# A one-core transformer layer: six key chunks of the first unit's maxima taken during projection, and three last stages joined into one

## The chip, the cores and the metric

The kernel runs on one core of a Trainium2 chip. A core has five engines that run their own programs: TensorE (PE, matmuls), VectorE (DVE), ScalarE (ACT), GpSimd (POOL) and SyncE (SP, which here only issues transfers). They meet at semaphores, and each takes its instructions strictly in program order. The time is that of the device from the first to the last instruction, in microseconds; lower is better.

## The reference

One pre-norm transformer layer on 4096 tokens of width 256, in float32:

```python
x = x + attn(layernorm(x), W_qkv, W_out)      # 16 heads of 16, causal with ALiBi:
#   softmax over k >= q of (q.k / 4 - slope * |q - k|), then @ v, then @ W_out
x = x + moe(layernorm(x), ...)
#   router: 64 experts in 8 groups, top 4 groups, top 8 experts per token, weights scaled by 2.5
#   each expert: silu(x w1') * (x w3') w2', capacity 256; plus one shared expert
```

In this reference a query attends to itself and to *later* keys (the mask leaves out keys before the query), so the first block of queries sees all keys.

## The kernel before

Tokens go in 8 blocks (`NB`) of 512 (`QB`), a block in 4 tiles (`TB`) of 128 rows. There are 4 groups of 4 heads (`HJ`), and a *unit* is one block of queries with one group of heads: 32 units. Unit 0 has 8 key chunks of 512 keys, the last units have one.

**project** (a piece of its own with a border at its end): per block b, DVE normalises block b+1 (`bn_stats`, `bn_aggr`, a root on ACT (`root_of`), a reciprocal, four normalisations), PE makes the transposed projections of Q and K in `MC` = 4 parts of 512 columns, each into a bank of its own (`banks`), ACT copies each part into `whole`, DVE masks its high bits into `parts[:, m, 0]`, POOL subtracts to get the low bits, SP stores both (`qk_parts`). PE also turns block b+1 (`turn_block`) and makes V, which DVE copies (`vpad`, L597) and SP stores (L444). Blocks 2 to 5 run in a hardware loop (`Fori`).

**attend_and_route** (second piece): every unit needs, before its softmax, the maximum of the scores of each query row. For unit 0 this is a lead of its own (the loops at L1045 and L1485): PE scores pairs of tiles of 128 queries by 512 keys into the two banks of `pair`, DVE takes the maxima (L1251 for the diagonal chunk with the mask `diagonal`, L1492 for the seven others), 128 tiles in 64 pairs. Then `split_top(0)` and `top_rows(0)` turn the maxima into rows that `keep_top(0)` on SP (L832) writes into the queries; the first real scores (L918) wait for that. SP's queue in this piece is a list written out by hand: constants, the queries and 8 key chunks of unit 0 (8 transfers a chunk, L815 and L817), constants again (L841 to L848), the queries of unit 1, three more chunks, six values, the queries of units 2 and 3, and then `keep_top(0)`. Later units' maxima go through the banks of `ring` (L895, L1260) between the steps of the unit before. After each block the output projection, router and shared expert of that block run as *ticks* on DVE and *fills* on PE between the steps. POOL adds x (`add_x`; for the last block DVE, L1327), adds up counts, and scatters each token's row into its experts' slots by 32 indirect transfers a block (L1210). The row index is one buffer, which waits for all scatters of the block before.

**experts** (third piece): SP loads slots and weights, PE turns, multiplies, ACT and DVE gate, POOL adds each expert's rows into one of two accumulators in memory by indirect transfers (L1658; expert e into `acc[e % 2]`). **add_up** (fourth piece): SP loads `acc0` and ACT `acc1` block by block, DVE adds, SP stores the result.

Of the kernel before, what the change touches and what calls it, by code (L numbers as in the profile page):

```python
# [292 lines left out]
K_KEPT = 11  # L293


def build(nc, x, w_qkv, w_out, gate_w, e_bias, w_packed, s_gate, s_up, s_down,
# [15 lines left out]
    with ExitStack() as kernel_scope:  # L312
# [13 lines left out]
        with ExitStack() as before_weights:  # L326
            keys = sb(before_weights, "keys", [P, K_KEPT, 2, QB], F32R)
            probs = sb(before_weights, "probs", [P, PROBS, HJ, QB])
            queries = sb(before_weights, "queries", [P, QUERIES_KEPT, 2, QB], F32R)
        weights = sb(kernel_scope, "weights", [P, W_KEPT, W_ROW])  # L330
        w_in = [sem(kernel_scope, f"w_in{n}") for n in range(W_KEPT)]
        with ExitStack() as layer_scope:
# [4 lines left out]
            with ExitStack() as scope:  # L337
                project(nc, scope, sb, sem, x, w_qkv, gate_w, s_gate, s_up, s_down, c_ident, c_q_rows, c_k_rows,
                        q_rows_d, k_rows_d, qk_d, v_d, pair, single, mix, misc, ident, g_t, sg_t, su_t, sd_t)
            with ExitStack() as scope:  # L340
                attend_and_route(nc, scope, sb, sem, x, w_out, e_bias, q_rows_d, k_rows_d, c_masks, c_diagonal, c_eye, c_before,
                                 c_tri, c_slot, c_ids, c_spare, qk_d, v_d, slots_d, acc_d,
                                 pair, ring, mix, ident, g_t, sg_t, su_t, sd_t, keys, probs, queries, weights, w_in, w_packed)
        with ExitStack() as scope:
            experts(nc, scope, sb, sem, w_packed, w_in, slots_d, acc_d, pair, ring, ident, weights)
        with ExitStack() as scope:
            add_up(nc, scope, sb, sem, acc_d, out)
# [15 lines left out]
def project(nc, scope, sb, sem, x, w_qkv, gate_w, s_gate, s_up, s_down, c_ident, c_q_rows, c_k_rows,  # L363
                        q_rows_d, k_rows_d, qk_d, v_d, pair, single, mix, misc, ident, g_t, sg_t, su_t, sd_t):
# [18 lines left out]
    banks = [single[0], single[1], mix, misc]  # L383
# [19 lines left out]
    rows_copied = sem(scope, "rows_copied")  # L403
    qk_stored = [sem(scope, f"qk_stored{m}") for m in range(MC)]
# [5 lines left out]
    def blocks(eng, body):  # L410

        body(0, 0, 0)
        body(1, 1, 0)
        with eng.Fori(1, NB // 2 - 1) as r:
            for half in range(2):
                body(2 * r + half, half, r)
        body(NB - 2, 0, NB // 2 - 1)
        body(NB - 1, 1, NB // 2 - 1)
# [5 lines left out]
    with nc.Block() as block:  # L424
        @block.sync
        def _(sp):
# [23 lines left out]

            sp.dma_start(q_rows_d, c_q_rows).then_inc(rows_copied, 16)
            sp.dma_start(k_rows_d, c_k_rows).then_inc(rows_copied, 16)
            for b in range(2):
                load(b + 2, b)
                body(b, b, 0)
            with sp.Fori(1, NB // 2 - 1) as r:
                for half in range(2):
                    load(2 * r + half + 2, half)
                    body(2 * r + half, half, r)
            for b in (NB - 2, NB - 1):  # L460
                body(b, b % 2, b // 2)
            for m in range(MC):
                sp.wait_ge(qk_stored[m], 16 * NB)
# [18 lines left out]
        def _(pe):  # L482
# [24 lines left out]

            def body(b, half, r):
                wait(pe, xt_copied, b + 1)
                for m in range(MC):  # L510
                    wait(pe, whole_done, MC * (b - 1) + m + 1)
                    for c in range(DC):
                        last = nc.tensor.matmul(banks[m][:], wq[:, c, m * P:(m + 1) * P], xn_t[:, half, c, :],
                                                start=(c == 0), stop=(c == DC - 1))
                    last.then_inc(qk_ready, 1)
                if follows(b):
                    turn_block(b + 1, 1 - half)
                wait(pe, v_copied, b)
# [4 lines left out]
                last.then_inc(v_ready, 1)  # L523
# [4 lines left out]
        def _(act):  # L528
# [19 lines left out]
            def body(b, half, r):  # L548
                if follows(b):
                    root_of(b + 1)  # L550
                for m in range(MC):
# [4 lines left out]
                    nc.scalar.activation(whole[:, m], banks[m][:], ACT.Copy, scale=scale).then_inc(whole_done, 1)  # L556
# [6 lines left out]
        def _(dve):  # L563
            dve.wait_ge(vpad_set, 4)

            def normalize(b, half, r):
                wait(dve, x_in[half], 16 * r + 16)
                for n in range(TB):
                    nc.vector.bn_stats(stats[:, n, :], xin[:, half, n, :]).then_inc(stats_done, 1)
# [1152 lines left out]
```

## Time and profile before

| | |
|---|---|
| runs | 2353.66 us median of 3 (2341.85 to 2357.69) |
| profiled execution | 2346.77 us, span 2345.0 us |
| mean granted clock of TensorE | 0.94 |
| busy: PE, DVE, ACT, POOL | 88%, 72%, 56%, 26% |

The page has a row of shares per engine, slices of the span, the costliest groups of instructions and the transfers. A timeline row gives the start, the length, the engine (with a q where its queue issues a transfer), the line in the code, the operation with what it writes and reads, how many were merged, and in brackets the idle time before it with what ended that. The clock is given as a share of 2.4 GHz: 1.00 is that level, 0.50 is 1.2 GHz.

### The profile page before, as it was taken

To read this page: it belongs to the slowest core of one execution; us is meant where nothing else is said; L and a number is where in the kernel's file an instruction comes from. 1 tells how busy PE (TensorE), PEld (TensorE's weight loads), DVE (VectorE), ACT (ScalarE), POOL (GpSimd) and SP (SyncE) were. 2 spreads that over 40 slices of the span, in tenths; PEclk is the share of its full clock that TensorE was granted. 3 is DMA by queue.
4 is the path that set the end of the run, shared out by engine and by line. 5 is a ranking of instruction groups with operands and counts; after the bars stand their busy time and mean duration, and the time that the engine had idled before them with its cause. 6 is when DMAs were issued, how large, how long until landed. Compare 5 with 4: busy or idle time off the path is not lost. (4 is left out here: it accounts for less than half of the span.)

```text
span 2345.0 us, 43472 instructions
## 1 busy us (share of the span) xinstructions
PE 2066.5 (88%) x16414; PEld 1027.0 (44%) x16414; DVE 1693.4 (72%) x3908; ACT 1314.0 (56%) x1640; POOL 600.8 (26%) x587
## 2 busy tenths in 40 slices
PE   6958999999999999999999999999999984387780
PEld 4513344334444444444444444444445553365660
DVE  3578999998999878978888888878877754122221
ACT  2202777877777777766767676666665641122230
POOL 2400111112000023000330023005023346566773
PEclk9955999999999999989999999999999987699995
DMA  6853344445222234222322233223232106299987
GB/s 211 319 120 94 124 143 136 133 145 164 71 60 68 71 98 120 67 55 70 100 74 65 56 98 79 55 76 89 62 93 49 49 19 234 73 221 217 178 152 244
DMA packets 212911, 266.89 MB, mean 114 GB/s; under 512 B 38147, under 2 KB 135085, under 8 KB 212689
## 3 DMA queue, kind: packets, MB, share of 16 engines
q1 hardware_dynamic: 171584, 200.36, 29.8%
q0 software_dynamic: 39440, 59.06, 10.8%
q10 hardware_dynamic: 1680, 4.72, 0.5%
q8 instruction: 130, 2.13, 0.4%
q14 instruction: 77, 0.62, 0.1%
HBM read 177.19 MB, written 119.72 MB: 127 GB/s over the span
## 5 line engine op out<-in xcount | busy, mean ns | idle before, releaser
L1099 ACT ACTIVATE probs<-pair 128x1024 f32<-128x1024 f32 (+3 forms) x1152 | 1094.8, 955 | 309.7 <-PE pair L918 227.2
L1260 DVE TENSOR_REDUCE maxima<-ring 128x1 f32<-128x512 f32 x1680 | 1061.8, 683 | 144.1 <-PE ring L895 140.7
L934 PE MATMUL mix<-probs,vals 128*32 128x256 f32 (+3 forms) x8192 | 675.0, 401 | 0.6 <-ACT probs L1099 0.4
L895 PE MATMUL ring<-keys,queries 50*128 50x512 f32 (+3 forms) x2176 | 646.5, 481 | 29.2 <-DVE maxima L1260 15.0
L918 PE MATMUL pair<-queries,keys 58*128 58x512 f32 (+3 forms) x2304 | 558.9, 409 | 7.5 <-ACT gate_up L1140 4.0
L895 PEld LDWEIGHTS ring<-keys,queries 50*128 50x128 f32 x2176 | 264.7, 186 | 514.6 <-DVE maxima L1260 310.8
L1251 DVE CUSTOM_DVE_ANT_0 ring<-ring,diagonal 128x512 f32<-128x512 f32 x496 | 234.4, 513 | 97.8 <-PE ring L895 96.5
L934 PEld LDWEIGHTS mix<-probs,vals 128*32 128x32 f32 x8192 | 163.0, 108 | 309.5 <-issue 207.4
L1210 POOL DMA_INDIRECT slots<-rows,index x256 | 250.9, 980 | 163.1 <-DVE index L1463 88.1
L918 PEld LDWEIGHTS pair<-queries,keys 58*128 58x128 f32 x2304 | 259.4, 188 | 58.8 <-issue 34.0
L1658 POOL DMA_INDIRECT acc<-ye,slot_n x128 | 197.2, 1541 | 90.8 <-ACT ye L1616 65.1
L1224 POOL TENSOR_TENSOR total_in<-total,chosen 128x64 f32<-128x64 f32 x8 | 3.0, 374 | 835.5 <-DVE chosen L1426 835.5
L1631 DVE COPY slot_t<-pair 128x512 f32<-128x512 f32 x64 | 44.2, 691 | 126.5 <-PE pair L1566 126.5
L1578 PE MATMUL pair<-slot_t,weights 128*128 128x256 f32 x512 | 124.9, 388 | 0.0
L1566 PE MATMUL pair<-ident,slot_n 128*128 128x128 f32 x256 | 42.3, 290 | 91.1 <-DMA slot_n<-slots 90.9
L1185 POOL DMA_DIRECT2D slots<-empty x64 | 34.6, 541 | 326.9 <-PE pair L918 244.9
L1616 ACT ACTIVATE ye<-ring,slot_n 128x256 f32<-128x256 f32 x128 | 53.7, 471 | 91.4 <-DMA acc<-ye,slot_n 83.4
L1638 DVE TENSOR_TENSOR xhid<-pair,xsilu 128x256 f32<-128x256 f32 x64 | 27.2, 424 | 101.0 <-ACT xsilu L1608 99.1
L1578 PEld LDWEIGHTS pair<-slot_t,weights 128*128 128x128 f32 x512 | 94.7, 195 | 11.1 <-issue 0.4
L1107 ACT COPY top_out<-pair 8x512 f32<-8x512 f32 x32 | 18.4, 576 | 125.6 <-PE pair L970 125.6
L895 PE MATMUL pair<-keys,queries 50*128 50x512 f32 (+3 forms) x128 | 49.0, 767 | 38.9 <-DVE maxima L1492 18.7
L1608 ACT ACTIVATE xsilu<-pair 128x256 f32<-128x256 f32 x64 | 24.6, 384 | 99.7 <-PE pair L1578 99.7
(154 smaller groups left out, 1573.2 us busy)
## 6 DMA issues: line engine op xcount, KB each, us to landing
keys<-qk_parts SPq DMA_DIRECT2D x864, 64.0 KB
vals<-v_padded SPq DMA_DIRECT2D x144, 256.0 KB, 2.9
weights<-in_experts SPq DMA_DIRECT2D x64, 384.0 KB, 6.7
slots<-empty POOLq DMA_DIRECT2D x64, 324.0 KB, 2.8
slot_n<-slots SPq DMA_DIRECT2D x64, 324.0 KB, 3.6
qk_parts<-parts SPq DMA_DIRECT2D x32, 512.0 KB, 2.8
queries<-qk_parts SPq DMA_DIRECT2D x192, 64.0 KB
v_padded<-vpad SPq DMA_DIRECT2D x8, 1024.0 KB, 5.0
```

The lines of the kernel that those rows point to most:

```text
L895: return nc.tensor.matmul(into[:, 0:QB - hidden], queries[rows, u % QUERIES_KEPT, l, n * P:(n + 1) * P], keys[rows, (chunks_before[u] + r) ...
L918: last = nc.tensor.matmul(into[:, a, 0:n], keys[rows, at, l, k % TB * P:(k % TB + 1) * P], queries[rows, u % QUERIES_KEPT, l, 0:n], start= ...
L934: last = nc.tensor.matmul(mix[VW * j:VW * (j + 1), first:end], vals[:, at, k % TB, VW * j:VW * (j + 1)], probs[:, i % PROBS, j, first:end] ...
L1099: nc.scalar.activation(probs[:, i % PROBS, 2 * l:2 * l + 2, 0:n], pair_of(("scores", u, i, l))[:, :, 0:n], ACT.Exp).then_inc(pair_taken, 1)
L1210: nc.gpsimd.indirect_dma_start(slots_d, bass.IndirectOffsetOnAxis(ap=index8[:, n, k:k + 1], axis=0), rows[:, b % 2, n, :], None, bounds_ch ...
L1251: return nc.vector.tensor_tensor_reduce(scores, scores, diagonal[:, 0:width], 1.0, LOWEST, ALU.add, ALU.max, maxima[:, n, j:j + 1, 0])
L1260: nc.vector.tensor_reduce(maxima[:, n, j:j + 1, r], tile_bank(v, t)[:, 0:QB - hidden], AX.X, ALU.max).then_inc(tiles_maxed, 1)
L1566: last = nc.tensor.transpose(pair[e % 2][:, 0, c * CAP + s * P:c * CAP + (s + 1) * P], slot_n[:, e % LOADS, s, c * P:(c + 1) * P], ident[:])
L1578: last = nc.tensor.matmul(pair[e % 2][:, 1, k * CAP:(k + 1) * CAP], weights[:, e % W_KEPT, first:first + FE], slot_t[:, e % 2, c, :], star ...
L1616: nc.scalar.activation(ye[:, e % 4, s, :], ring[:, e % 2, s * D:(s + 1) * D], ACT.Copy, scale=slot_n[:, e % LOADS, s, W_COL + e:W_COL + e ...
L1631: nc.vector.tensor_copy(slot_t[:, e % 2].rearrange("p c s -> p (c s)"), pair[e % 2][:, 0, :]).then_inc(slot_copied, 1)
L1658: nc.gpsimd.indirect_dma_start(acc_d[a], bass.IndirectOffsetOnAxis(ap=slot_n[:, e % LOADS, s, ID_COL:ID_COL + 1].bitcast(I32), axis=0), ye ...
```

## The change

`LEAD_CHUNKS` = 6 of unit 0's 8 key chunks get their maxima in the project stage: from block 2 on, block b scores the 16 tiles of chunk b - 2, alternately in the banks `mix` and `misc`, and DVE takes the maxima between its own steps. The projections have two banks in place of four. SP loads the queries of unit 0 and each chunk after the V store of the following block; the attention piece starts with the two chunks that are left and no longer loads the eight. The loops over blocks are unrolled. `Experts` holds the former third and fourth pieces and is called from within the second, so their borders are replaced by waits. The x of the last block is loaded by POOL ahead of block 6's scatters into a free half of `attended`. The core of the diff:

```diff
+LEAD_CHUNKS = NB - 2
+LEAD_TILES = LEAD_CHUNKS * TB * HJ
 def project(...)
-    banks = [single[0], single[1], mix, misc]
+    banks = [single[0], single[1]]
+    lead_banks = [mix, misc]
     def blocks(eng, body):
-        body(0, 0, 0)
-        body(1, 1, 0)
-        with eng.Fori(1, NB // 2 - 1) as r:
...
+        for b in range(NB):
+            body(b, b % 2, b // 2)
+    def lead_tile(b, t):
+        return b - 2, t // HJ, t % HJ, t // HJ * P if b == 2 else 0
 SP
+            def load_lead(c):
+                if c == 0:
+                    sp.wait_ge(rows_copied, 32)
+                for m in range(MC):
+                    sp.wait_ge(qk_stored[m], 16 * (c + 1))
+                for a in range(2):
+                    if c == 0:
...                        (four query loads)
+                    for n, part in enumerate(K_PART):
+                        sp.dma_start(k_to[...], k_rows[part, 0, a, :, :, bass.ts(c, QB)]).then_inc(k_in[c], 16)
+                    sp.dma_start(k_to[...], k_places[a, :, :, bass.ts(c, QB)]).then_inc(k_in[c], 16)
+            for b in range(NB):
+                if b + 2 < NB:
+                    load(b + 2, b % 2)
                 body(b, b % 2, b // 2)
+                if b:
+                    load_lead(b - 1)
+            load_lead(NB - 1)
 PE
+            def score_lead(b, t):
+                if b < 2:
+                    return
+                r, n, j, hidden = lead_tile(b, t)
+                if t == 0:
+                    pe.wait_ge(k_in[r], 16 * 2 * (len(K_PART) + 1))
...
+                count = TB * HJ * r + t
+                if count >= 2:
+                    pe.wait_ge(lead_maxed, count - 1)
+                nc.tensor.matmul(lead_bank(b, t)[:, 0:QB - hidden], queries[...], keys[...]).then_inc(lead_scored, 1)
             def body(b, half, r):
                 wait(pe, xt_copied, b + 1)
                 for m in range(MC):
-                    wait(pe, whole_done, MC * (b - 1) + m + 1)
+                    wait(pe, whole_done, MC * b + m - 1)
                     for c in range(DC):
...
+                        score_lead(b, DC * m + c)
                 if follows(b):
                     turn_block(b + 1, 1 - half)
+                for t in range(8, 10):
+                    score_lead(b, t)
                 wait(pe, v_copied, b)
                 for n in range(TB):
...
+                    score_lead(b, 10 + n)
+                for t in range(14, 16):
+                    score_lead(b, t)
 DVE
+            def body(b, half, r):
                 for n in range(TB):
+                    if follows(b):
+                        take_stats(b + 1, 1 - half, n)
+                    max_lead(b, n)
                 if follows(b):
+                    take_variance(b + 1)
+                max_lead(b, 4)
+                if follows(b):
+                    invert_root(b + 1)
+                max_lead(b, 5)
+                for n in range(TB):
+                    if follows(b):
+                        normalize(b + 1, 1 - half, n)
+                    if n % 2:
+                        max_lead(b, 6 + n // 2)
                 for m in range(MC):
                     wait(dve, whole_done, n + 1)
...                        (mask out the high bits)
+                    max_lead(b, 8 + m)
+                max_lead(b, 12)
+                max_lead(b, 13)
                 wait(dve, v_ready, b + 1)
...                        (copy V)
+                max_lead(b, 14)
+                max_lead(b, 15)
 def attend_and_route(...)                  SP
-            load_queries(0)
-            for c in range(n_chunks(0)):
-                load_keys(*chunks[c])
...
+            sp.wait_ge(total_done, TB * NB)
+            sp.wait_ge(base_out, 16 * (NB - 1))
+            sp.wait_ge(last_base_out, 16)
+            sp.wait_ge(scattered, 16 * TB * TOPK * NB)
+            later.sync(sp)
 PE and DVE
-            for t in range(0, n_tiles(0), 2):
+            for t in range(LEAD_TILES, n_tiles(0), 2):
 POOL
+            def load_last_x():
+                for n in range(2):
+                    taken_by_act(pool, (NB - 2, "heads", n))
+                pool.dma_start(attended[:, NB % 2], tile_rows(x, NB - 1)).then_inc(x_tile_in, 16)
...
                 pool.wait_ge(chosen_done, b + 1)
+                if b == NB - 2:
+                    load_last_x()
...
-                if b < NB - 1:
+                if b < NB - 2:
                     load_x(b + 1)
 class Experts: def sync(self, sp)
+        sp.wait_ge(self.out_ready, E)
+        sp.wait_ge(self.added[0], 16 * CC * E // NACC)
+        for b in range(NB):
+            sp.dma_start(self.sum_in[:, b, 0], self.accs[0][b]).then_inc(self.came[b], 16)
 def scalar(self, act)
+        act.wait_ge(self.added[1], 16 * CC * E // NACC)
+        for b in range(NB):
+            act.dma_start(self.sum_in[:, b, 1], self.accs[1][b]).then_inc(self.came[b], 16)
```

## Rows read from the trace of the kernel before

**Rows 1.** Busy time by stretch: length, each engine (instructions), granted clock, transfers' share, GB/s.

```profile
23.46:116.20 92.74, 91.43 (x312) 55.29 (x312) 51.95 (x129) 26.49 (x46) 42.68 (x32) 1.00 0.81 289
121.11:204.35 83.24, 49.77 (x131) 19.12 (x131) 70.91 (x89) 0.00 (x0) 2.35 (x7) 0.50 0.55 118
```

**Rows 2.** Timeline of DVE in the project stage, block 1 to 2, and block 7's V copy.

```profile
49.77 1.40 DVE L569 BATCH_NORM_STATS2 stats<-xin 128x6 f32<-128x256 f32 x4
...
52.27 1.38 DVE L580 TENSOR_SCALAR xn<-xin,meanvar,rstd 128x256 f32<-128x256 f32 x4
53.56 0.75 DVE L592 TENSOR_SCALAR parts<-whole 128x512 int32<-128x512 int32 x2
54.49 1.23 DVE L592 TENSOR_SCALAR parts<-whole 128x512 int32<-128x512 int32 x1 [0.17 <-ACT whole L556]
...
114.93 1.22 DVE L597 COPY vpad<-pair 128x1024 f32<-128x1024 f32 x1 [2.40 <-PE pair L521]
```

**Rows 3.** SP's queue in the attention stage, and the V store's row among the page's transfers.

```profile
125.85 1.24 SPq L815 DMA_DIRECT2D keys<-qk_parts  x3
...
158.55 1.48 SPq L841 DMA_DIRECT2D keys<-k_rows  x4
...
192.84 0.28 SPq L806 DMA_DIRECT2D queries<-q_rows  x1
207.63 1.52 SPq L832 DMA_DIRECT2D queries<-top_out  x2
...
v_padded<-vpad SPq DMA_DIRECT2D x8, 1024.0 KB, 5.0
```

**Rows 4.** Timeline of PE in the attention stage: the first lead tiles and the first real scores.

```profile
131.53 1.22 PE L895 MATMUL pair<-keys,queries 50*128 50x512 f32 x4 [16.64 <-DMA keys<-k_rows]
...
213.46 1.08 PE L918 MATMUL pair<-queries,keys 58*128 58x512 f32 x2
```

**Rows 5.** Timeline of PE, ACT and POOL in one block of the project stage.

```profile
59.63 3.60 PE L513 MATMUL ring<-xn_t,wq 128*128 128x512 f32 x8
63.08 1.08 ACT L556 ACTIVATE whole<-ring 128x512 f32<-128x512 f32 x2
65.18 5.42 POOL L477 TENSOR_TENSOR parts<-whole,parts 128x512 f32<-128x512 f32 x4 [5.69 <-DVE parts L592]
```

**Rows 6.** Timeline of DVE: single reduces of a later unit, back to back.

```profile
213.69 4.87 DVE L1260 TENSOR_REDUCE maxima<-ring 128x1 f32<-128x512 f32 x8
```

**Rows 7.** Busy time by stretch, as in rows 1, around two turns of the clock.

```profile
1940.00:1944.00 4.00, 0.59 (x3) 0.18 (x1) 0.00 (x0) 0.59 (x1) 3.09 (x4) 0.92 1.04 390
...
2028.00:2032.00 4.00, 2.16 (x9) 1.64 (x10) 0.81 (x2) 0.30 (x1) 0.00 (x0) 0.50 0.97 323
2032.00:2036.00 4.00, 4.00 (x13) 3.17 (x14) 0.57 (x1) 0.39 (x1) 0.00 (x0) 0.56 0.87 337
```

**Rows 8.** Timeline of all engines around the last block, the slot loads and the last sums.

```profile
1940.62 0.59 ACT L1130 COPY x<-pair 128x512 f32<-128x512 f32 x1 [1.14 <-PE pair L985]
...
1947.43 1.29 DVE L1327 TENSOR_TENSOR x<-x,x_tile 128x512 f32<-128x512 f32 x2 [12.08 <-DMA x_tile<-in_L_attn_x]
...
1970.42 0.97 POOL L1210 DMA_INDIRECT slots<-rows,index  x1 [0.30 <-issue]
...
1979.11 0.99 POOL L1210 DMA_INDIRECT slots<-rows,index  x1 [5.36 <-DVE index L1463]
...
2019.05 0.97 POOL L1210 DMA_INDIRECT slots<-rows,index  x1 [0.30 <-issue]
2027.01 3.85 SPq L1546 DMA_DIRECT2D slot_n<-slots  x8
...
2306.46 1.54 POOL L1658 DMA_INDIRECT acc<-ye,slot_n  x1 [0.30 <-issue]
2311.92 3.98 SPq L1679 DMA_DIRECT2D sum_in<-acc  x8
```

More of the change, by code:

```diff
@@ L329, in build @@
             queries = sb(before_weights, "queries", [P, QUERIES_KEPT, 2, QB], F32R)
+        with ExitStack() as before_weights:
+            sum_in = sb(before_weights, "sum_in", [P, NB, NACC, TB, D])
         weights = sb(kernel_scope, "weights", [P, W_KEPT, W_ROW])
+        diagonal = sb(kernel_scope, "diagonal", [P, QB])
+        maxima = sb(kernel_scope, "maxima", [P, TB, HJ, NB])
+        k_in = [sem(kernel_scope, f"k_in{n}") for n in range(K_KEPT)]
+        q_in = [sem(kernel_scope, f"q_in{n}") for n in range(QUERIES_KEPT)]
+        diagonal_in = sem(kernel_scope, "diagonal_in")
         w_in = [sem(kernel_scope, f"w_in{n}") for n in range(W_KEPT)]
@@ L451, in _ @@
+            sp.dma_start(diagonal[:], c_diagonal).then_inc(diagonal_in, 16)
             sp.dma_start(q_rows_d, c_q_rows).then_inc(rows_copied, 16)
             sp.dma_start(k_rows_d, c_k_rows).then_inc(rows_copied, 16)
[L453 to L459, printed above, removed]
@@ L506, in _ @@
             turn_block(0, 0)
+            def score_lead(b, t):
[4 more added lines that the diff above has]
+                    pe.wait_ge(k_in[r], 16 * 2 * (len(K_PART) + 1))
+                    if b == 2:
+                        pe.wait_ge(q_in[0], 16 * 2 * (len(Q_PART) + 1))
+                count = TB * HJ * r + t
+                if count >= 2:
+                    pe.wait_ge(lead_maxed, count - 1)
+                rows = slice(j % 2 * HALF, j % 2 * HALF + TOP_ROW)
+                nc.tensor.matmul(lead_bank(b, t)[:, 0:QB - hidden], queries[rows, 0, j // 2, n * P:(n + 1) * P],
+                                 keys[rows, r, j // 2, hidden:QB], start=True, stop=True).then_inc(lead_scored, 1)
             def body(b, half, r):
@@ L564, in _, with max_lead, take_stats, take_variance @@
             dve.wait_ge(vpad_set, 4)
[L566 to L569, printed above, removed]
+            def max_lead(b, t):
+                if b < 2:
+                    return
+                r, n, j, hidden = lead_tile(b, t)
+                if b == 2 and t == 0:
+                    dve.wait_ge(diagonal_in, 16)
+                dve.wait_ge(lead_scored, TB * HJ * r + t + 1)
+                scores = lead_bank(b, t)[:, 0:QB - hidden]
+                if b == 2:
+                    nc.vector.tensor_tensor_reduce(scores, scores, diagonal[:, 0:QB - hidden], 1.0, LOWEST, ALU.add,
+                                                   ALU.max, maxima[:, n, j:j + 1, 0]).then_inc(lead_maxed, 1)
+                else:
+                    nc.vector.tensor_reduce(maxima[:, n, j:j + 1, r], scores, AX.X, ALU.max).then_inc(lead_maxed, 1)
+            def take_stats(b, half, n):
+                if n == 0:
+                    wait(dve, x_in[half], 16 * (b // 2) + 16)
+                nc.vector.bn_stats(stats[:, n, :], xin[:, half, n, :]).then_inc(stats_done, 1)
+            def take_variance(b):
                 for n in range(TB):
@@ L1089, in _ @@
                     fill(b, kind, n)
+            later.tensor(pe)
         @block.scalar
@@ L1666, in add_up @@
[L1666 to L1694 removed]
+            later.vector(dve)
```

397 lines of the change are left out of this document (201 added, 196 removed).

## The prediction

> **What bounds the kernel now.** I read the busy time by stage first, then the timelines of the engines in the stages that the change touches, SP's queue, the granted clock, and the end. In the project stage TensorE is busy 91.43 of 92.74 us and VectorE 51.95 [rows 1]: PE sets the pace, and DVE has room. In the first unit's maxima VectorE is busy 70.91 of 83.24 us, PE waits for it at half clock, and ACT does nothing [rows 1]. So the idea, maxima moved into DVE's room, is read straight from the page. Whether it pays hangs on what the moved tiles wait for in the project stage, where every engine takes its work in program order.
>
> **The project stage.** Before, the copy of V of block 1 ended near 49.8 and that of block 7 at 116.15 [rows 2]: 66.3 us for six blocks, 11.05 each. Call V the end of a block's V copy. The new blocks 2 to 7 hold 16 score tiles each; I follow one from V to V.
>
> The wait at the first tile. `score_lead(b, 0)` waits for chunk b-2, whose eight loads stand in SP's queue behind the V store of block b-1, so behind V itself. A load costs SP 0.41 us of issue (1.24 for three), a chunk 4.09 (eight chunks from 125.85 to 158.55) [rows 3]. From the first issue of a chunk to the first matmul on it took 5.68 us (125.85 to 131.53) [rows 3, 4]. With the store's issue and five waits before it, I put 0.7: S0 starts at V + 6.4. In between DVE has only two tiles and one statistics of the old order (1.6 us by the rows below); the rest is idle, and PE stands at S0 with all its project matmuls queued behind. For block 2 the eight query loads come too: another 3.4 (by SP's issue of 0.41 each), S0 at V + 9.8. The x loads that now stand behind a chunk on SP are used a block later and cost nothing.
>
> The Trainium skill (DMA: Bandwidth & Descriptors, Queues, rings and completion order) says that SP's transfers share one ring on each engine and are taken in ring order. By that the chunk would also stand behind the 1 MB store of V, which lands in 5.0 us [rows 3]; S0 would be at about V + 7, and the six blocks 4 us longer. No row before has a store right ahead of a chunk, so this stays outside the sum.
>
> S0 to the end of the fourth maximum. Between tiles PE has one projection of 0.86 us (eight instructions 3.60, two each) [rows 5]. A 512-wide reduce costs DVE 0.61 (eight in 4.87) [rows 6]; a tile costs PE 0.40 at half clock (four in 1.22 while it stood at 0.50, less for those that overlap) [rows 4], so by estimate 0.23 at full clock. After PE's last work at 1940.6 the clock fell to 1.2 GHz at 1943.4 (0.92 of that window), and it rose to 2.4 GHz at 2035.5, 5.7 us after PE had begun at 2029.8 [rows 7]. PE's idle of 6.4 us per block is longer than that 2.8, so I take a first stretch at half clock: S0, then 1.72 + 0.40 per tile until 5.6, and S3 ends at 6.2, its maximum at 7.0. At full clock it would be 4.3.
>
> The root. ACT's program has `root_of(b+1)` ahead of `whole(0)`, and the variance now comes after the fourth maximum. With two banks instead of four, PE's third projection waits for `whole(0)`. Aggregate, variance, root and reciprocal took 1.1 from 51.2 to 52.27 [rows 2]; 0.9 of it, a copy of 0.54 (1.08 for two) [rows 5], projection 0.86, tile 0.23, two handovers of 0.1 and the maximum 0.61 make 3.4: fifth maximum at 10.4. Three more tiles and the four normalisations (1.38 [rows 2]) take 3.65, so 14.05.
>
> The split. Alone, two mask-outs took 0.75; the one under POOL's subtraction took 1.23 [rows 2], POOL's four took 5.42 [rows 5]. Now a maximum lies between them, so each next one meets the subtraction before it: 0.43, then three of 1.36 (a quarter of 5.42) + 0.37 (half of 0.75) with a little for the handover, 1.77 (the maxima between are inside), three further maxima 1.83, the V copy 1.23: 8.8. V comes 22.85 after S0, and the block takes 29.25 us. At full clock throughout it is 20.15 + 6.4 = 26.55. At half clock throughout PE is the bound: about 30 + 6.4 = 36.3.
>
> Block 2 has the diagonal's shorter tiles (I put 1.2 less for them) but the longer wait: 31.5 (28.8, 39.7). Block 7 has no next block to normalise: 26.55 (23.9, 31.8). Six blocks: 31.5 + 4 x 29.25 + 26.55 = 175, against 66.3: **+108.7 us** (full clock 158.9, +92.6; half clock 216.7, +150). After the last V SP still issues two chunks, 8.2, before the stage can end, which costs 9.6 from V in place of the 4.96 of before (116.15 to about 121.1 [rows 1, 2]): **+4.7**.
>
> **What is removed.** Call A the start of the attention stage. PE and DVE have 16 of 64 pairs of tiles left: a quarter of the 83.24 us [rows 1] less the diagonal, 21, done by A + 25 with the top rows. But SP's queue now sets the end. It still has all issues from 158.55 to 193.12 [rows 3], 34.6 us, and two loads ahead: 35.5, and `keep_top(0)` comes behind them. Before, it was issued at 207.63, A + 86.5, and the first real scores started at 213.46, A + 92.35 [rows 3, 4]. Now they start between 38.0 (second issue 0.77, a small landing near 1.8) and 41.3 (the 5.83 of before). I take the earlier, since the tiles that filled the 5.83 are done while SP issues: **-54** (51 to 54.3).
>
> **The end.** The add of the last x started at 1947.43 and waited for its load; ACT's last copy ended at 1941.21 [rows 8]. With x there (POOL issues that load some 20 us earlier, ahead of the weights' burst, in a gap before block 6's scatters), the second add ends 6.8 sooner. The last scatters start at 1979.11; they can't gain all of it, since the index buffer waits for the scatters of block 6 (the last from 1970.42 [rows 8]), one issue earlier now, plus landing: start near 1973.7, **-5.4** (4 to 6.8). From the last scatter's end, 2020.02, to the slot loads 7.0 passed; from the last add's end, 2308.0, to the sum loads 3.9 [rows 8]. Both hold a landing and a piece's border; without border at most the 3.9 is left: **-3.7** (3.1 to 6). The sum loads of `acc0` wait only for its own last add, two issues earlier, and lose the border: 5.2 sooner, those of `acc1` 1.5; all share the DMA engines: **-4.5** (1.5 to 5.2). Unrolled loops, shared scopes and the early table load I cost at nothing: PE was busy 99% of the project stage [rows 1], so no loop turn stood out.
>
> **Sum.** 108.7 + 4.7 - 54 - 5.4 - 3.7 - 4.5 = +45.8. The profiled execution is 2346.8 us (span 2345.0), the median of the runs shown 2353.7, 0.3% above it. **Forecast 2393 us, slower by 2%.**
>
> **Rivals.** *Full clock:* PE's 6.4 us of idle do not bring the clock down, or it is back at once. For it: the windows of 1940 to 1944 and 2028 to 2036 are only two cases [rows 7]. 92.6 in place of 108.7: 2376.
>
> *Half clock throughout:* with the root's second gap of 2.3 us right after the slow stretch, the clock never rises within a block. For it: in the first unit's maxima PE was busy 49.77 of 83.24 us and stayed at 0.50 throughout [rows 1]. +150 gives 2434. The Trainium skill (TensorE: Matmul & The Clock Gate, Loop structure matters more than you think) warns of just this form, a wait for a transfer ahead of each group of matmuls, which then run cold; how far is for the trace.
>
> *Faster:* the key loads turn out hidden, because S0 is not reached before they land; then DVE alone sets the block. Its old work is 51.95 over eight blocks and a little, 6.4, and 16 reduces are 9.8: 16.2 (block 2 13.8, block 7 12.9), together 91.5, +25.2 in place of 108.7: 2309. It decides once the six blocks average under 21.5 us, where the other terms' -62.9 is spent. Against it: V is also where SP is released, and DVE has 1.6 us of work between V and the first moved tile. *Half hidden:* two of the three losses (wait, root, split) are smaller than reckoned, blocks of 21 to 25: 2345 to 2368.
>
> *The end brings nothing:* the x load or the border are replaced by another wait; +13.6 on any case, which only widens it.
>
> **Chances.** Forecast 0.48 (2375 to 2410 with its small terms), full clock 0.17, half clock 0.12, hidden 0.10, half hidden 0.13. A measurement of this kernel tells about 1%, 23.5 us, from no change: below 2323 is the hidden case with a little of the next, 0.11; 2323 to 2370 the half hidden and a third of the full-clock case, 0.19; above it 0.70. The range of 2355 to 2436 leaves out the hidden case, the lower part of the half hidden one and the upper end of the half-clock one, 0.2 in all.
>
> **What would show it.** The V copies of blocks 2 to 7 lie 26 to 32 us apart, not 11. In each block PE stands idle some 6 us at the first `lead_scored` tile, released by the `keys` load, with the clock at 0.5 just after it. DVE waits about 2 us at the fifth maximum for PE, PE for `whole`. The mask-outs last over 1 us. After A the `top_out` loads are issued at A + 35, right behind the last queries. DVE's last x add follows ACT's copy at once; no gap over 4 us lies between scatters and slot loads. The forecast is wrong if the block period stays below 21.5 us.

## The result, and the profile after

| | before | after |
|---|---|---|
| median of the runs | 2347.97 us (4 runs) | 2442.22 us (4 runs) |
| ratio, 95% interval | 1 | 1.0391 (1.0343 to 1.0438) |
| profiled execution, span | 2346.77, 2345.0 | 2442.1, 2440.0 |
| mean granted clock | 0.94 | 0.92 |

Slower by 3.9%. The direction was forecast (2393 us, +2%), the size was not: 2442 lies 6 us above the range. The two profiled spans differ by 95.0 us; cut at the same points as in the prediction, from [rows 1 to 4] and [rows 8] and the rows below, the difference falls into these terms:

| term | forecast | measured |
|---|---|---|
| up to block 1's V copy (unrolled, more loads) | 0 | +1.1 |
| six blocks of the project stage, V to V | +108.7 | **+153.4** |
| end of the stage | +4.7 | +5.8 |
| stage start to first real scores | -54 | **-54.3** |
| first real scores to the weight loads | 0 | +6.1 |
| x loaded early | -5.4 | -5.7 |
| scatters' start to slot loads (no border) | -3.7 | -5.4 |
| slot loads to last add | 0 | -3.0 |
| last sums | -4.5 | -3.0 |
| sum | +45.8 | +95.0 |

The end and the lead came out nearly as reckoned. The miss is the project stage. Busy time by stretch of the kernel after, one row per block 2 to 7 from V copy to V copy (length, PE, PEld, DVE, ACT, POOL with their instructions, granted clock, transfers' share, GB/s), which answers to [rows 1]:

```profile
50.97:89.36 38.39, 25.15 (x56) 10.38 (x56) 15.13 (x48) 3.39 (x6) 5.07 (x4) 0.69 0.32 106
89.36:124.25 34.89, 24.91 (x57) 9.90 (x56) 16.95 (x39) 3.39 (x6) 5.06 (x4) 0.76 0.37 128
124.25:164.39 40.14, 29.43 (x58) 11.28 (x56) 17.64 (x36) 3.39 (x6) 5.06 (x4) 0.66 0.30 104
164.39:199.10 34.71, 25.30 (x58) 9.90 (x56) 17.71 (x36) 3.39 (x6) 5.07 (x4) 0.75 0.33 116
199.10:237.40 38.30, 28.55 (x58) 10.82 (x56) 17.70 (x36) 3.39 (x6) 5.07 (x4) 0.64 0.26 93
237.40:270.70 33.30, 24.79 (x48) 9.05 (x46) 14.93 (x22) 2.39 (x4) 5.06 (x4) 0.74 0.30 105
```

A block takes 33 to 40 us in place of 11.05, at a mean clock of 0.64 to 0.76 where it was 1.00, and no engine is busy for three quarters of it. The timeline of the block from 124.25 to 164.39 shows what it waits for (start, length, engine, line, operation, in brackets the idle time before it and its end):

```profile
124.33 0.36 SPq L460 DMA_DIRECT2D v_padded<-vpad  x1
124.87 2.58 SPq L486 DMA_DIRECT2D keys<-qk_parts  x3
...
130.40 0.59 SPq L488 DMA_DIRECT2D keys<-k_rows  x1
...
132.63 0.79 PE L558 MATMUL mix<-keys,queries 50*128 50x512 f32 x1 [7.91 <-DMA keys<-k_rows]
133.35 2.07 PE L566 MATMUL ring<-xn_t,wq 128*128 128x512 f32 x2
...
135.35 0.79 PE L558 MATMUL ring<-keys,queries 50*128 50x512 f32 x1
...
142.97 0.20 ACT L599 ACTIVATE std<-var_eps 128x4 f32<-128x4 f32 x1 [25.91 <-DVE var_eps L652]
143.08 1.07 ACT L617 ACTIVATE whole<-ring 128x512 f32<-128x512 f32 x2
143.72 2.07 PE L566 MATMUL ring<-xn_t,wq 128*128 128x512 f32 x2 [2.12 <-ACT whole L617]
...
146.55 0.69 DVE L640 TENSOR_REDUCE maxima<-mix 128x1 f32<-128x512 f32 x1 [3.61 <-PE mix L558]
```

This is the longest of the six blocks. The order is the forecast one: the keys are issued behind the V store, PE stands 7.91 us at the first tile, ACT's `root_of` holds `whole` (25.91 us of waiting for the variance), and that holds PE's third projection for another 2.12. What differs is the speed of the work behind these waits: a projection half and a tile follow at 2.72 us a pair (132.63 to 135.35). TensorE's clock in windows of 2 us of the same block (length, PE busy, clock, transfers' share, GB/s):

```profile
126.00:128.00 2.00, 0.00 (x0) 1.00 1.02 341
128.00:130.00 2.00, 0.00 (x0) 0.56 0.68 179
...
132.00:134.00 2.00, 1.37 (x2) 0.50 0.71 232
...
142.00:144.00 2.00, 0.28 (x1) 0.50 0.01 4
...
154.00:156.00 2.00, 2.00 (x9) 0.61 0.00 0
156.00:158.00 2.00, 2.00 (x10) 1.00 0.00 0
```

The clock fell to 1.2 GHz while PE waited for the keys and was back at 2.4 GHz only near 155.6, 23 us after the first tile; the gap at the root lies inside this stretch. The block from 199.10 has the same form. In the three others that have a gap at the root, the clock came back 5 to 8 us after the first tile and fell once more at the root, as here in the block from 164.39 (PE idle from 180.23 to 182.22):

```profile
180.00:182.00 2.00, 0.23 (x1) 0.00 (x0) 1.15 (x6) 0.52 (x2) 0.00 (x0) 1.00 0.00 0
182.00:184.00 2.00, 1.77 (x3) 0.58 (x3) 0.00 (x0) 0.66 (x2) 0.00 (x0) 0.71 0.00 0
184.00:186.00 2.00, 2.00 (x3) 0.50 (x2) 0.78 (x2) 0.00 (x0) 0.00 (x0) 0.50 0.00 0
```

Behind the first tile the six blocks ran 15, 11, 23, 11, 20 and 13 us at 1.2 GHz. From the attention stage on, the timeline of after that answers to [rows 3, 4, 8]:

```profile
281.47 0.37 SPq L887 DMA_DIRECT2D masks<-c_masks  x1
...
315.90 0.28 SPq L905 DMA_DIRECT2D queries<-q_rows  x1
316.23 1.52 SPq L931 DMA_DIRECT2D queries<-top_out  x2
...
319.55 0.80 PE L1019 MATMUL pair<-queries,keys 58*128 58x512 f32 x2 [5.63 <-DMA queries<-top_out]
...
2052.77 0.59 ACT L1232 COPY x<-pair 128x512 f32<-128x512 f32 x1 [1.14 <-PE pair L1086]
2053.39 0.69 DVE L1438 TENSOR_TENSOR x<-x,attended 128x512 f32<-128x512 f32 x1 [0.96 <-ACT x L1232]
...
2125.88 0.97 POOL L1318 DMA_INDIRECT slots<-rows,index  x1 [0.31 <-issue]
2128.03 4.13 SPq L1662 DMA_DIRECT2D slot_n<-slots  x8
```

`keep_top` goes out 34.8 us after the stage's start, right behind the last queries, and the first real scores 38.1 after it. The last x add follows ACT's copy at once. From the last scatter's end to the slot loads pass 1.2 us where it was 7.0.

### The profile page after: what moved, and what is told of

Read it like the earlier page. It is cut to its first block, busy times and chain, and to the rows that moved or that the text cites. A ratio compares the mean times of both kernels' runs of the same rounds, so it can differ in the third digit from the quotient of the medians.

```text
span 2440.0 us, 43283 instructions
## 1 busy us (share of the span) xinstructions
PE 2133.1 (87%) x16414; PEld 1040.3 (43%) x16414; DVE 1702.5 (70%) x3948; ACT 1314.1 (54%) x1640; POOL 599.4 (25%) x587
## 4 chain that ended last, share of the span: by engine, by line
PE 55%; DVE 14%; DMA 8%; issue 5%; POOL 4%; SPq 1%; ACT 1%; ACTq 0%; POOLq 0%
PE mix L1035 19%; PE ring L996 16%; DVE maxima L1371 11%; PE pair L1019 9%; PE pair L1086 5%; DMA acc<-ye,slot_n 5%; POOL slots L1318 2%; POOL acc L1795 1%; DMA slot_n<-slots 1%; PE pair L1071 1%; PE pair L1704 1%; DVE ring L1362 1%; DMA sum_in<-acc 1%; PE pair L1092 1%; PE pair L1081 1%
## 5 line engine op out<-in xcount | busy, mean ns | idle before, releaser
L566 PE MATMUL ring<-xn_t,wq 128*128 128x512 f32 x128 | 101.5, 904 | 11.7 <-ACT whole L617 10.6
L514 POOL TENSOR_TENSOR parts<-whole,parts 128x512 f32<-128x512 f32 x32 | 40.7, 1275 | 225.5 <-DVE parts L692 225.5
```

The lines of the kernel that those rows point to most:

```text
L566: last = nc.tensor.matmul(banks[m % 2][:], wq[:, c, m * P:(m + 1) * P], xn_t[:, half, c, :], start=(c == 0), stop=(c == DC - 1))
```

## The experiments

The theory after the result: the wait for the keys costs its 8 us a block and, through the clock, about as much again; the gap at the root keeps the clock down. Rivals: the wait alone; the tiles' own work; SP's queue. All ratios below are to the kernel before on the same chip. The third to fifth columns are from each profiled execution: the six blocks from V to V, stage start to first real scores, and from there to the weight loads ("middle").

| kernel | median us, ratio (95%) | six blocks | to scores | middle |
|---|---|---|---|---|
| before | 2347.97 | 66.3 | 92.35 | 1719.2 |
| after | 2442.22, 1.0391 (1.0343 to 1.0438) | 219.7 | 38.1 | 1725.2 |
| keys early | 2366.51, 1.0077 (1.0036 to 1.0118) | 152.5 | 38.2 | 1735.0 |
| root late | 2420.16, 1.0328 (1.0277 to 1.0379) | 195.2 | 38.1 | 1726.7 |
| both | 2345.96, 0.9988 (0.9965 to 1.0011) | 137.4 | 37.6 | 1725.0 |
| warm wait | 2417.79, 1.0311 (1.0255 to 1.0366) | 202.5 | 37.6 | 1724.1 |
| both, pairs | 2344.91, 0.9957 (0.9927 to 0.9988) | 119.4 | 37.6 | 1735.0 |
| + top rows first | 2327.66, 0.9920 (0.9890 to 0.9949) | 117.4 | 32.0 | 1731.5 |
| + last keys late | 2325.94, 0.9909 (0.9885 to 0.9933) | 117.5 | 35.9 | 1736.2 |
| end only | 2331.18, 0.9922 (0.9889 to 0.9954) | 66.3 | 91.7 | 1723.7 |
| end, all keys early | 2347.55, 0.9983 (0.9940 to 1.0026) | 72.0 | 84.1 | 1734.8 |
| end, first keys early | 2323.31, 0.9914 (0.9883 to 0.9944) | 66.3 | 84.0 | 1720.6 |
| end, x late | 2362.7 (one run) | 66.3 | 91.7 | 1748.5 |

**Keys early.**

```diff
+                if b:
+                    load_lead(b - 1)
                 body(b, b % 2, b // 2)
-                if b:
-                    load_lead(b - 1)
```

> Edit: on SP the key loads of block b-1 go out ahead of the stores of block b, so they land about one block before their scores. The computation is whole. Theory (the wait for the keys is 8 us of each of six blocks, and TensorE's idleness in it is what takes the clock to 1.2 GHz for most of the rest): the wait of 8 us goes and with it most of the half-clock time; blocks of 24 to 28 us between V copies in place of 36.6, the time falls by 50 to 75 us, to 2367 to 2392. Rival 1 (the clock stays low because of the gap at the square root and the alternation of projections and tiles): only the wait goes, 6 x 8 = 48 us or less, 2394 or more, and the granted clock of the blocks stays at .65 to .75. Rival 2 (the stores, now queued behind the key loads on SP, take the wait's place): the split waits for its stores, less than 15 us gained.

The six blocks fell by 67.2 us, of which the waits were 47.8 (the table of waits of after: PE at the first tile for the keys, 6 times). So the wait brought down more than itself, as the theory says, and the stores queued behind the loads did not take its place. But the mean clock stayed at 0.81 to 0.91 in five of the six blocks. Only one ran at 1.00, although its gap at the root (1.99 us) was as long as the others':

```profile
77.69:100.27 22.58, 20.03 (x57) 8.69 (x56) 16.95 (x39) 3.39 (x6) 5.09 (x4) 1.00 0.59 191
```

This block does the same work in the same order at full clock: from its first tile (78.10) to the fourth maximum 5.6 us, root 3.55, to the eighth maximum 4.3, split 8.65. It serves below to estimate the clock's share.

**Root late.** On ACT:

```diff
-                if follows(b):
-                    root_of(b + 1)
                 for m in range(MC):
+                    if m == 2 and follows(b):
+                        root_of(b + 1)
                     wait(act, qk_ready, MC * b + m + 1)
```

> Edit: ScalarE takes the square root of the next block's variance after the second projection copy instead of ahead of the first. The computation is whole; the wait for the keys stays. Theory (the root holds the first copy, that holds the third projection, TensorE idles a second time and the clock falls again): TensorE's gap of 2 to 3 us and VectorE's of 3.6 us in each of six blocks go, and in the blocks where the clock fell again it comes back earlier: 12 to 30 us gained, 2412 to 2430. Rival 1 (the gap's own length only, no clock effect): 6 x 2 = 12 us or less, clocks of the blocks as before (.64 to .76). Rival 2 (the copies only move the gap to the normalisation, which now waits for the root): no gain.

24.5 us of blocks and 22 of the median: inside the theory's bounds. The gap's own length is given as 10.1 us in the table of waits (five times, 2.1 at most), so this is also more than the gap. The mean clock was 0.79 to 0.82 in four blocks and 0.66 in two. With no gap at the root it fell only once a block: in four during the wait for the keys, in the two others some 2 us before it.

**Both.** The two diffs above together.

> Edit: both of the two edits, key loads ahead of the stores and the square root after the second copy. The computation is whole. Theory: no gap of TensorE over 2 us is left in a block, the clock stays at 2.4 GHz, and a block is bounded by the alternation of projections, tiles and copies: 19 to 24 us between V copies, 75 to 105 us gained in the six blocks, 2337 to 2367. Rival (each tile's own cost bounds the block at either clock): 60 us or less gained, 2382 or more.

Busy time by stretch of four blocks, and PE's timeline in one of them:

```profile
76.63:97.13 20.50, 19.96 (x57) 8.69 (x56) 16.96 (x39) 3.61 (x6) 5.08 (x4) 1.00 0.66 217
97.13:117.97 20.84, 20.07 (x58) 8.69 (x56) 17.70 (x36) 3.61 (x6) 5.09 (x4) 1.00 0.60 198
117.97:138.79 20.82, 20.07 (x58) 8.69 (x56) 17.57 (x36) 3.61 (x6) 5.08 (x4) 1.00 0.60 195
138.79:162.83 24.04, 23.27 (x58) 9.45 (x56) 17.59 (x36) 3.61 (x6) 5.09 (x4) 0.86 0.44 149
```

```profile
99.74 1.12 PE L566 MATMUL ring<-xn_t,wq 128*128 128x512 f32 x2
100.80 0.49 PE L558 MATMUL mix<-keys,queries 50*128 50x512 f32 x1
101.22 1.12 PE L566 MATMUL ring<-xn_t,wq 128*128 128x512 f32 x2
102.27 0.49 PE L558 MATMUL ring<-keys,queries 50*128 50x512 f32 x1
```

82.3 us are back in the blocks, and the kernel equals the one before. Without the waits PE is busy 20.07 of 20.84 us at 2.4 GHz: TensorE is the bound, not VectorE (17.7). A block with a moved chunk then costs 20.8 where one without cost 11.05, 9.8 more; the lead gives back 54.3 / 6 = 9.05 for it. So the move is worth nothing even without a wait. The clock did not stay at 2.4 GHz throughout, as the theory had it: the first block still had a gap of 2.96 us (clock 0.75), and in each of the last two it stood at 1.2 GHz for 7 us, although no gap ahead of that was longer than 0.5 us. What took it down there was not tried.

**Warm wait.** After, with PE busy while it waits:

```diff
                 if t == 0:
+                    pe.wait_ge(whole_done, MC * b)
+                    for k in range(7):
+                        nc.tensor.matmul(banks[1][:], wq[:, k % DC, 0:P], xn_t[:, b % 2, k % DC, :], start=True, stop=True)
                     pe.wait_ge(k_in[r], 16 * 2 * (len(K_PART) + 1))
```

> Edit: the changed kernel, and in each of the six blocks TensorE multiplies seven more projections into an unused bank while it waits for the keys (their results are overwritten; the output is whole). The wait, the root and the order stay. Theory (the idleness in the wait costs the clock, and the clock as much as the wait itself): the clock stays at 2.4 GHz over the wait, the block's work after it runs at the lengths of the run with both edits, and blocks of 28 to 31 us in place of 36.6: 35 to 50 us gained, 2392 to 2407. Rival 1 (the wait is the cost and the clock hardly matters, since VectorE and the copies bound the blocks): under 10 us gained, 2432 or more. Rival 2 (the root's gap alone takes the clock down again after the warm wait): 15 to 25 us gained, clock of the blocks about .8.

The second rival. PE's timeline at the root in the block from 121.15, and the clock in windows of 2 us:

```profile
133.20 0.50 PE L562 MATMUL ring<-keys,queries 50*128 50x512 f32 x1
...
135.82 2.07 PE L570 MATMUL ring<-xn_t,wq 128*128 128x512 f32 x2 [2.12 <-ACT whole L621]
```

```profile
133.00:135.00 2.00, 0.70 (x2) 1.00 0.00 0
135.00:137.00 2.00, 1.18 (x2) 0.57 0.01 4
137.00:139.00 2.00, 2.00 (x4) 0.50 0.00 0
...
143.00:145.00 2.00, 2.00 (x3) 0.50 0.00 0
145.00:147.00 2.00, 2.00 (x10) 0.87 0.00 0
```

The added work left PE 1.13 us of idle before the keys came, and the clock stayed at 2.4 GHz over that. Then it fell in the root's 2.12 us, and stayed down for the next 9 to 10 us although PE was busy all through them. In the four other blocks with a gap at the root it fell there too, for 3 to 10 us. So the wait for the keys can be enough by itself (four blocks of root late), and the root's gap mostly is: of ten such gaps of 2 us, in this run and with the early keys, nine were followed by 1.2 GHz. The wait's own clock loss could only show with the root's gap gone: 17.2 us of blocks here, against 67.2 for the early keys.

**Tiles in pairs** (on top of both): two tiles behind a whole projection in place of one behind each half, and two behind every second matmul pair of V.

```diff
                         if c == DC - 1:
                             last.then_inc(qk_ready, 1)
-                        score_lead(b, DC * m + c)
+                    for c in range(DC):
+                        score_lead(b, DC * m + c)
```

> Edit: the run with both edits (2345.96 us), and each pair of tiles follows a whole projection (both halves) in place of one tile behind each half; the V matmuls likewise. The computation is whole. Theory (a projection half and a tile that alternate cost 1.48 us where .85 and .21 of columns are streamed, so every change between them costs about .2 us of TensorE, and TensorE bounds the block): half of the changes go, 2 to 2.5 us of each of six blocks, 2331 to 2335. Rival (VectorE or the two banks bound the block, a pair has to wait for both maxima): no gain or some us lost, 2345 to 2360.

18.0 us came off the six blocks, more than expected. A moved chunk costs 8.0 us where the clock stayed at 1.00 (19.0 less 11.05) and 8.85 on the average of the six, about what the lead gives back. In PE's timeline two halves and two tiles take 2.35 us where they took 2.95 (99.74 to 102.69):

```profile
67.97 1.98 PE L566 MATMUL ring<-xn_t,wq 128*128 128x512 f32 x4
...
70.32 1.99 PE L566 MATMUL ring<-xn_t,wq 128*128 128x512 f32 x4
```

The time stands at the rival's edge, not in the theory's range: by the ratios the kernel gained only 0.3%, 7 us, and the two intervals overlap. Its profiled middle was 10 us longer than that of the run with both, in code that the edit doesn't touch; how far the middle moves is told below.

**Top rows first** (on top of pairs). On SP:

```diff
+            keep_top(0)
             load_queries(2)
             load_queries(3)
-            keep_top(0)
```

> Edit: as the run with tiles in pairs, and SP sends the first unit's top rows ahead of the queries of the third and fourth unit. The computation is whole. Theory (in the run with both edits TensorE idled 5.33 us for the top rows, whose issue stood behind 6.8 us of query issues on SP): the first real scores start 5 to 6.8 us earlier, 2325 to 2330. Rival (the values or VectorE's first maxima end as late): 0 to 2 us gained against the run with pairs.

First scores 5.6 us earlier after the stage's start (32.0 for 37.6), inside the expectation. So SP's list of issues did set the start of the scores.

**End only.** The project stage and the lead as before; also the diagonal chunk's maxima and the eight chunks' loads are back in the attention piece.

```diff
-LEAD_CHUNKS = NB - 2
+LEAD_CHUNKS = 0
-    banks = [single[0], single[1]]
+    banks = [single[0], single[1], mix, misc]
-                if b:
-                    load_lead(b - 1)
-            load_lead(NB - 1)
...
+            load_queries(0)
+            for c in range(n_chunks(0)):
+                load_keys(*chunks[c])
```

> Edit: the project stage and the first unit's eight chunks of maxima as in the kernel before; only the merged piece of attention, experts and sums and the early x load are kept. The computation is whole. Theory (the gains of the end were 5.7 + 5.8 + 3.0 + 3.0 = 17.5 us and do not hang on the lead, and the middle's 6 us were the first unit's clock or noise): 2330, a ratio of .9925 to the kernel before. Rival 1 (the middle's 6 us belong to the merged piece, its code or buffers): 2337, ratio .995. Rival 2 (the end's gains are given back in the middle): same as before.

2331.18 for an expected 2330: the merged end and the early x are worth 16.5 us against the kernel before on the same chip (2347.74), 0.8%, and hang on nothing of the lead. The nearness is luck, since the interval reaches from 11 to 26 us and holds the first rival's 0.995 too. The profile decides: weights to slot loads 83.1 us for 94.4, slot loads to the end 7.5 us shorter, middle 4.6 longer. The six blocks took 66.3 us as before, so the unrolled loops cost nothing.

**End, x late.** As end only, and:

```diff
-                if b == NB - 2:
-                    load_last_x()
-                if b < NB - 2:
+                if b < NB - 1:
                     load_x(b + 1)
```

> Edit: the run with the end only, and the last block's x rows are loaded as in the kernel before, behind its predecessor's store, into the same tile. The computation is whole. Theory (the x add then waits for that load, and the last scatters start later): from the weights' first issue to the slot loads about 88.5 to 89 us where it was 83.1 with the early load and 94.4 in the kernel before, so that of the 11.3 us gained there 5.5 to 6 belong to the early load and the rest to the border that is gone. Rival (the border alone does it, the early load is hidden): 83 to 84 us.

88.0 us from weights to slot loads (1960.25 to 2048.29), between 94.4 and 83.1: the early x is worth 5.0, the border 6.4. DVE's add waits again, 11.74 us for `x_tile`. The run's time is longer by its middle, 1748.5 us.

**End, all keys early.** As end only, with the changed kernel's loads on SP:

```diff
 LEAD_CHUNKS = 0
                 body(b, b % 2, b // 2)
                 if b:
                     load_lead(b - 1)
             load_lead(NB - 1)
```

> Edit: no maxima in the project stage at all (its blocks as in the kernel before), but the first unit's key loads stay on SP in that stage, and the merged end stays. The computation is whole. Theory (the stage with the moved chunks pays for each chunk about what the lead saves, 9.8 us a block at best against 9.1; what is free is the wait for the keys at the start of the lead, 10.4 us from the stage's end to the first tile before, 2.4 with the keys loaded): 8 us under the run with the end only, 2323, ratio .989. Rival (the key loads slow the stage's blocks, their stores or x loads, as they did in the changed kernel): 2331 or more.

The rival. SP's queue in one block:

```profile
71.73 0.40 SPq L465 DMA_DIRECT2D xin<-in_L_attn_x  x1
72.68 3.56 SPq L457 DMA_DIRECT2D qk_parts<-parts  x4
76.35 1.17 SPq L460 DMA_DIRECT2D v_padded<-vpad  x1
77.70 3.72 SPq L486 DMA_DIRECT2D keys<-qk_parts  x3
...
84.53 0.39 SPq L465 DMA_DIRECT2D xin<-in_L_attn_x  x1
```

A turn of SP takes 12.8 us, longer than the 11.05 of a block, and three key loads behind the V store take 3.72 us of issue, not 1.24 [rows 3]. The blocks lost 5.6 us, and the attention stage started 14.6 us after the last V copy (5.0 with the end only): 15.2 us lost for 7.6 gained at the lead's start. The profiled middle is 11 us longer here too.

**End, first keys early.** As end only, but the first unit's queries and chunk 0 are loaded in the project stage:

```diff
                 body(b, b % 2, b // 2)
+                if b in (2, 4):
+                    load_first(0, "queries" if b == 2 else "keys")
...
-            load_queries(0)
-            for c in range(n_chunks(0)):
+            for c in range(1, n_chunks(0)):
                 load_keys(*chunks[c])
```

> Edit: the run with the end only, and of the first unit's loads only its queries (behind block 2's stores on SP) and its first key chunk (behind block 4's) go out in the project stage; the other seven chunks stay behind the border. The computation is whole. Theory (in the run with all key loads in the project stage SP alone issued for about 12.8 us a block, so it became the stage's bound, and the last chunk's loads delayed the border to 14.6 us after the last V copy where it was 6.2; without these two losses the first tile starts 2.5 us after the border and not 10.4): blocks of 11.2 us, 7 to 8 us under the run with the end only, 2323, ratio .989. Rival (the second chunk, now first behind the border, is late instead, or VectorE's pace of the lead hides the start): 2329 or more.

By the profile as expected: the blocks are whole again (66.3), the first tile starts 2.2 us after the stage's start (9.8 with the end only), the first scores at 84.0 in place of 91.7. The ratio, 0.9914, does not tell it from the end only (0.9922). PE's timeline:

```profile
122.99 1.22 PE L999 MATMUL pair<-keys,queries 50*128 50x512 f32 x4 [8.38 <-DMA eye<-c_eye]
```

**Last keys late** (on top of pairs and top rows first):

```diff
-            load_lead(NB - 1)
...
             sp.dma_start(eye[:], c_eye.bitcast(BF16)).then_inc(masks_in, 16)
+            load_keys(*chunks[NB - 1])
```

> Edit: the run with pairs and top rows first (2327.66), and the last key chunk's loads are issued behind the border, ahead of the unit rows, in place of the end of the project stage. The computation is whole. Theory (from the last V copy to the border's first issue went 6.8 us there and 5 to 6.2 without the key loads): 0.5 to 1.8 us gained, not to be told from no change; the lead's second chunk is not late, since its loads have the first chunk's 9 us. Rival (chunk 7 is late at the lead, or the top rows stand 4 us later on SP): 2 to 4 us lost.

The attention stage started 1.85 us earlier (4.95 after the last V copy for 6.8), and the scores came 3.9 later after its start: both the theory's gain and the rival's loss, and no difference that a run could tell.

Four versions beat the kernel before by 0.8 to 0.9%, and their intervals overlap: two with the moved chunks, two without. So nothing here shows that the moved chunks gain anything. The simplest is the end only; with the first keys early it had the lowest median, 2323.31 us, on another chip.

## Why the prediction was right or wrong

**Right.** The mechanism of the wait, and that SP's program order makes it: PE stands at the first tile, released by `keys`. The root's hold on `whole` and the two banks' hold on the third projection. The split, 8.8 us forecast, 9.05 measured (155.34 to 164.39). The lead, -54 for -54.3, bounded by SP's queue as told. The early x, -5.4 for -5.7 (5.0 when undone alone).

**Wrong: the project blocks**, +108.7 for +153.4. In the block shown above, the longest of the six, piece by piece: wait 8.4 (forecast 6.4), to the fourth maximum 9.7 (7.0), root 4.9 (3.4), tiles and normalisations to the eighth maximum 8.1 (3.65), split 9.05 (8.8); together 40.1 for 29.25. The mean of the four blocks from 89.36 to 237.40 is 37.0: 7.8, 9.4, 4.6, 6.5 and 8.7.

The forecast lacks 7.75 us a block in this mean. Set against the block at full clock in the run with the early keys, by estimate 3.2 of them are the clock, 3.2 the tiles and 1.4 the wait (in the block shown 5.1, 3.5 and 2.0 of 10.9).

- *The step of the mechanism that failed is the clock*: "I take a first stretch at half clock", until 5.6 us after S0, and full clock from there on. That was read from one turn [rows 7], with no gap behind it. Measured, the blocks ran 11 to 23 us at 1.2 GHz after S0. In two of them the first stretch lasted through the root's gap, to 20 and 23 us after S0; in the three others with such a gap the clock rose and fell again there. So root, tiles and normalisations, reckoned at full clock, ran wholly or in part at half: 4.6 and 6.5 us, where the block at full clock has 3.55 and 4.3. Not seen at all was that the root's gap, counted at its own length, can take the clock down by itself (warm wait).
- The half-clock rival had 216.7 for the six blocks, where 219.7 was measured, and I gave it 0.12. Its reason, the root's second gap, came true, but not its "never rises": each block ran its split at 2.4 GHz. That the sums meet is partly luck, since the wait and the tile, which it undersized too, made up for that. The Trainium skill's warning (TensorE: Matmul & The Clock Gate, Loop structure matters more than you think) is borne out in part: the work behind the wait for the keys started at 0.50, and the blocks came to mean clocks of 0.64 to 0.76.
- *The tile was undersized*, which costs as much: 0.86 + 0.23 a pair at full clock and 1.72 + 0.40 at half, from a row where eight projections run back to back [rows 5] and one where four tiles do [rows 4]. Alternating, a pair takes 1.48 and 2.72. The run with pairs shows that the alternation is what costs: 0.6 us less for two pairs, with the same work. To the fourth maximum the block at full clock took 5.6 us where the sum had 4.3. Why a change between the two costs TensorE this much was not tested.
- *The wait was undersized*, 7.3 to 8.4 for 6.4 (10.9 for 9.8 in the first block): a chunk's issue was priced at 4.09 from a quiet queue [rows 3] and takes 6.1 behind the V store (124.87 to 130.99), three loads 2.58 in place of 1.24. The Trainium skill's rule of one ring for all of SP's transfers (DMA: Bandwidth & Descriptors, Queues, rings and completion order) would have put S0 at V + 7, nearer than the sum; the row shows the delay in the issues, and whether that rule is its cause was not tested.

**Small terms.** The border was priced at 3.7 and bounded at 6; it is worth 5.4 in the changed kernel and 6.4 with x late. The sums gave 3.0 for 4.5. The middle's +6.1 was not foreseen, and no run shows it to be an effect of the change: this part took 1719 to 1749 us over the kernels above, from one profile each, and the time of the kernel before alone spreads over 16 us.

The hidden and half hidden rivals, 0.23 together, are excluded by the waits; blocks of 21 to 25 us on average came only with both edits (22.9). The full-clock rival is excluded by the clock.

## What to carry to other kernels

Before filling an engine's idle time with moved work, ask which engine feeds that work: here VectorE had room, but each moved tile also cost TensorE, which was busy 99% of the stage, and 9.8 us a block were paid for 9.05 saved even when nothing waited. Where an in-order engine that sets the pace gets a new wait, price it with the clock: most gaps of 2 us were followed by half speed, for up to five times their length. And put loads a block ahead of their use, but count the issuing queue's turn against the block first (12.8 against 11.05 us made it the bound).

## What the runs showed of the hardware

- Gaps of 2.0 to 2.1 us on TensorE, with its clock at 1.00 before them, were followed in nine of ten cases (the runs with the warm wait and with the early keys) by 3 to 10 us at 1.2 GHz with PE nearly always busy, and in one by none. A gap of 7.91 us with a second of 2.12 behind it went with some 27 us at 1.2 GHz.
- The clock can also fall without such a gap: in three blocks of the run with both edits it stayed at 1.00, and in the two behind them it stood at 1.2 GHz for 7 us, with PE idle for 0.5 us at most ahead of it. No run shows the reason.
- A projection half and a tile that alternate take 1.48 us at 2.4 GHz, where a half among halves takes 0.86; two halves and then two tiles take 2.35.
- Issues on SP are not of one price: three key loads took 1.24 us in a quiet queue and 2.2 to 3.7 behind a 1 MB store.
- The middle of the kernel, the same work in all thirteen profiled executions, took 1719 to 1749 us. Its last sixth in three of them (busy time by stretch; the kernel before, the run with pairs, the run with x late):

```profile
1646.09:1932.62 286.53, 270.02 (x2278) 144.28 (x2277) 207.23 (x692) 172.89 (x241) 86.33 (x94) 0.96 0.20 54
```

```profile
1658.83:1947.99 289.16, 272.58 (x2204) 145.88 (x2204) 196.41 (x671) 166.14 (x234) 86.53 (x95) 0.92 0.20 53
```

```profile
1668.83:1960.25 291.42, 274.91 (x2214) 147.08 (x2210) 197.23 (x673) 166.89 (x235) 86.37 (x94) 0.91 0.19 50
```

The longer middles go with a lower clock there. So a difference of some 10 us between single profiles of this kernel, if it lies in that part, can't be put down to the edit; the terms of an edit are read from its own stretch. What sets the clock there was not tried.
